# A four-block layer pair on one core: slot routing in pairs of groups, first norm partly on ScalarE, gates ahead of the scatter

## Chip, cores, metric

One core of one Trainium2 chip runs the whole program in one launch. The metric is device microseconds of that core, as the median of several executions.

## What is computed

The input `x` is 2 x 2048 x 128 in float32: 4096 tokens of 128 channels. Two layers follow each other, each a sum of two branches on a normalised input:

```python
xn = layernorm(x)                       # the first norm
x  = x + rwkv(xn) + slots(xn)           # layer 0
xn = layernorm(x)
x  = x + attn_block(xn) + moe(xn)       # layer 1
```

- `rwkv`: a second norm of `xn`, a mix of each token with the one before, products with Wk, Wv, Wr, a decaying running sum of the keys, a gate, a product with Wo.
- `slots`: `h = gelu(xn @ w1a + const)` (64 wide), `logits = h @ w2 + b2` (64 slots), the softmax over the best 8 of each token (`alpha`), sums of `xn` over tokens weighted by alpha into 64 slots per batch element, a GRU step and a small attention among the slots, and alpha times the resulting slot values.
- `attn_block`: a gated scan, attention of 16 heads over a window of 128, and a gated feed-forward of 512, each with an RMS norm and a residual.
- `moe`: a router picks 2 of 8 experts for each token, with gates that sum to 1. An expert is `gelu(ln(x) @ W1 + b1) @ W2 + b2` with 512 hidden channels.

## The kernel before, in words

Tokens are held in 32 tiles of 128 (token on the partition). Four tiles make a group (8 groups of 512 tokens), eight tiles a quarter. Each engine has its own program, written out in order by hand, and meets the others through semaphores. There is no planner: an instruction whose wait isn't met holds up all that stands behind it on its engine. Bank numbers are PSUM banks.

**Layer 0, first part.** VectorE (DVE) takes the statistics of a quarter (L1376, L1379), GpSimd (POOL) takes the root (`root`, L481), and DVE writes the normalised quarter into `XN` (L1406). `ROOTS` at the top of the file is the order in which POOL takes the roots of all norms. TensorE (PE) turns a group of XN (`xn_turn`, L617), ScalarE (ACT) copies it (`xn_turned`, L1071), PE forms the hidden product (`hidden`, L633) on output partitions 0 to 63, ACT applies the Gelu (L1079), PE forms the logits (`logits`, L642), and DVE finds the best eight (`best_eight`, L1510 to L1517), all this group by group. `LAG = 6` shifts the rwkv part behind it: ACT scales with the second root (`second_norm`, L1060) and copies the turned rows (`xh_turned`, L1084), POOL forms the difference to the token before (`difference`, L501 to L509), DVE mixes (`mix`, L1526), PE multiplies (`mix_products`, L659), and DVE does the scan and the gates (`key_sums`, `first_added`, `gated`, L1534 to L1546). Before its first difference POOL adds XN to ACC quarter by quarter (L524) and writes token ids into a staging tile `FT` (`fill`, L516), which SyncE (SP) stores to the DRAM table `x_sorted` (L389). Eight fills are needed, and each waits until the store of the one before has landed. When all alphas of a batch element are done (`alpha_start`, `alpha_finish`, L1488 to L1503), PE forms the slot sums (L668).

**Layer 1, before the attention.** DVE computes for each token where its two expert rows go (`best_two`, `positions`; the last instruction is the cast at L1743). From then on POOL scatters 64 times 128 rows of `XL` (128 channels, token id, first expert) to `x_sorted` (`sort_row`, L557). The two gates `G12` are formed by `gates` (L1747 to L1751), after `add_scan(3)` and `x2_statistics(1)`.

**The expert section.** 36 blocks of 256 rows, in a loop for each expert. Per block: SP loads `XI`, PE turns it (L1022), ACT normalises (L1357), PE multiplies up (L1035), ACT applies the Gelu (L1362), PE multiplies down (L1043) into bank 5 and 6 for the two halves t = 0 and 1. DVE reads expert and id and forms the target rows (L1941 to L1951), adds the bias from PSUM into `YB` (L1953), and POOL scatters `YB` to `y_by_choice` in DRAM (L608). DVE writes target rows and YB of a half only when the scatter of the same half of the previous block has landed (`y_sent`). PE starts the next down product when both halves of YB are written (`y_copied`).

**The end.** When all scatters have landed, SP loads both choices of each group (16 loads of 256 KB in rows of 512 bytes, L459), DVE adds each tile times its gate (64 instructions, L1959), and SP stores a group when it is done (8 stores of 256 KB, L462).

## Time and profile before

| | us |
|---|---|
| median of 3 executions | 772.0 (770.41 to 772.26) |
| the profiled execution | 770.04 |
| its span, first to last instruction | 768.3 |
| PE busy | 621.3 (81%) |
| PE weight loads | 444.3 (58%) |
| DVE busy | 525.7 (68%) |
| ACT busy | 464.0 (60%) |
| POOL busy | 420.0 (55%) |

The profile is of one execution, and its times run from the first instruction of the span. Busy times overlap across engines, so none of them is the time. The chain of waits goes back from the last instruction to whatever released it, step by step, and so says which work set the end. It gives PE 36% of the span, POOL 17%, DVE 14%, DMA 13%, ACT 5%. "issue" is time for which it shows no cause.

### The profile page before, as it was taken

The page shows a single profiled execution, that of the slowest core. Times are in us where ns is not written, and L with a number is a line of the kernel's source. Part 1 is how long each engine was busy: PE and PEld are TensorE (multiplying, and loading weights), DVE is VectorE, ACT ScalarE, POOL GpSimd, SP SyncE. Part 2 cuts the span into 40 slices and gives each one's busy share as a digit, 9 for nine tenths or more (in the row PEclk, how much of TensorE's full clock was granted, in tenths as well). Part 3 has the DMA queues.
Part 4 walks back from the last instruction along what each step waited for, and adds up shares of the span by engine and source line. Part 5 has one row for each costly group of instructions (what it writes and reads, how often), then busy time and mean ns, then how long its engine had stood idle before and what let it go on. Part 6 is the DMA issues. An engine that isn't in the chain of part 4 may idle for free.

```text
span 768.3 us, 16711 instructions
## 1 busy us (share of the span) xinstructions
PE 621.3 (81%) x5346; PEld 444.3 (58%) x5346; DVE 525.7 (68%) x1490; ACT 464.0 (60%) x1184; POOL 420.0 (55%) x398
## 2 busy tenths in 40 slices
PE   2865877877685599989989999879999999999940
PEld 1533544755443356666656666636566899998930
DVE  6839987955966779998998999645555343333328
ACT  1354142566387789998999999844332465555520
POOL 3546340670376799999999788660000254554530
PEclk9978899977798779999999999999999999999975
DMA  8145000000068956635657810020000222222239
GB/s 291 42 116 124 9 1 28 1 0 1 18 169 195 233 113 96 90 61 81 92 97 106 113 20 3 3 110 0 1 1 0 53 69 70 69 70 68 69 102 265
DMA packets 77797, 58.55 MB, mean 76 GB/s; under 512 B 6688, under 2 KB 73760, under 8 KB 77472
## 3 DMA queue, kind: packets, MB, share of 16 engines
q1 hardware_dynamic: 73312, 48.69, 29.3%
q0 software_dynamic: 4416, 8.99, 4.3%
q8 instruction: 38, 0.62, 0.4%
q14 instruction: 31, 0.25, 0.1%
HBM read 34.82 MB, written 22.83 MB: 75 GB/s over the span
## 4 chain that ended last, share of the span: by engine, by line
PE 36%; POOL 17%; DVE 14%; DMA 13%; issue 13%; ACT 5%; SPq 1%; POOLq 0%; DVEq 0%; ACTq 0%
DMA y_by_choice<-BIG,DSTI 8%; POOL x_sorted L557 6%; POOL SM L589 5%; PE PS L1014 4%; POOL R L589 4%; PE PS L923 3%; PE PS L975 3%; DMA x_sorted<-SM 3%; PE PS L976 3%; PE PS L1043 3%; PE PS L1035 2%; PE PS L913 2%; PE PS L941 2%; DVE ACC L1959 2%; PE PS L659 2%
## 5 line engine op out<-in xcount | busy, mean ns | idle before, releaser
L1289 ACT ACTIVATE SM<-PS,NM 128x128 f32<-128x128 f32 x512 | 150.2, 402 | 16.5 <-DVE NM L1860 15.7
L608 POOL DMA_INDIRECT y_by_choice<-BIG,DSTI x72 | 69.1, 959 | 154.3 <-DVE BIG L1953 145.0
L589 POOL TENSOR_TENSOR SM<-SM,M 128x512 f32<-128x512 f32 x77 | 97.3, 1273 | 9.4 <-ACT SM L1300 8.9
L1362 ACT ACTIVATE BIG<-PS,CO 128x256 f32<-128x256 f32 x144 | 63.7, 473 | 55.7 <-PE PS L1035 55.7
L1856 DVE COPY_PREDICATED PS<-M,PS 128x512 f32<-128x512 uint32 x120 | 82.9, 691 | 15.2 <-PE PS L913 12.7
L1860 DVE TENSOR_REDUCE NM<-PS 128x4 f32<-128x512 f32 x128 | 88.2, 689 | 3.4
L1300 ACT COPY SM<-PS 128x512 f32<-128x512 f32 x128 | 80.9, 634 | 3.9 <-PE PS L923 3.9
L557 POOL DMA_INDIRECT x_sorted<-BIG,PJI x64 | 66.3, 1035 | 29.8 <-issue 29.6
L481 POOL TENSOR_TENSOR RS<-VE,MH 128x8 f32<-128x8 f32 (+1 forms) x25 | 40.6, 1631 | 69.2 <-DVE VE L1400 37.3
L923 PE MATMUL PS<-M,SM 128*128 128x128 f32 x512 | 72.3, 286 | 0.0
L1043 PE MATMUL PS<-BIG 128*128 128x128 f32 x576 | 70.6, 276 | 1.3 <-DVE BIG L1953 1.3
L1035 PE MATMUL PS<-BIG 128*128 128x256 f32 x288 | 68.2, 380 | 0.7 <-ACT BIG L1357 0.7
L589 POOL TENSOR_TENSOR R<-SM,M 128x512 f32<-128x512 f32 x51 | 65.8, 1296 | 5.3 <-ACT SM L1300 5.1
L1043 PEld LDWEIGHTS PS<-BIG 128*128 128x128 f32 x576 | 67.1, 192 | 1.7 <-ACT BIG L1362 1.5
L941 PE MATMUL PS<-SM,VN 128*9 128x128 f32 x960 | 51.9, 273 | 19.1 <-issue 13.8
L923 PEld LDWEIGHTS PS<-M,SM 128*128 128x128 f32 x512 | 59.3, 146 | 8.2 <-issue 7.3
L913 PE MATMUL PS<-BIG 48*128 48x256 bf16 (+1 forms) x512 | 50.9, 279 | 7.0 <-ACT SM L1289 6.1
L1035 PEld LDWEIGHTS PS<-BIG 128*128 128x128 f32 x288 | 52.0, 190 | 6.5 <-issue 1.0
L1347 ACT ACTIVATE SM<-PS 128x512 f32<-128x512 f32 x32 | 19.0, 596 | 43.4 <-PE PS L976 43.4
L1951 DVE CAST DSTI<-DST 128x1 int32<-128x1 f32 x72 | 11.1, 154 | 48.7 <-DMA y_by_choice<-BIG,DSTI 48.7
L941 PEld LDWEIGHTS PS<-SM,VN 128*9 128x9 f32 x960 | 23.1, 89 | 35.2 <-issue 21.4
L1922 DVE SCALAR_TENSOR_TENSOR SM<-SM,PS 128x512 f32<-128x512 f32 x32 | 22.0, 687 | 29.2 <-ACT SM L1347 29.2
(299 smaller groups left out, 1304.2 us busy)
## 6 DMA issues: line engine op xcount, KB each, us to landing
x_sorted<-SM SPq DMA_DIRECT2D x7, 715.0 KB, 5.9
BIG<-x_sorted SPq DMA_DIRECT2D x37, 130.0 KB, 2.2
BIG<-y_by_choice SPq DMA_DIRECT2D x16, 256.0 KB, 5.1
BIG<-k_parts SPq DMA_DIRECT2D x28, 144.0 KB
q_parts<-SM SPq DMA_DIRECT2D x8, 384.0 KB, 2.6
k_parts<-R SPq DMA_DIRECT2D x8, 384.0 KB, 3.4
BIG<-q_parts SPq DMA_DIRECT2D x32, 96.0 KB
BIG<-k_parts SPq DMA_DIRECT2D x32, 96.0 KB
```

What stands on the lines that cost most here:

```text
L557: pool.indirect_dma_start(xs_dram, bass.IndirectOffsetOnAxis(ap=PJI[:, n // TOP, n % TOP:n % TOP + 1], axis=0), XL[:, n // TOP, :], None). ...
L589: nc.gpsimd.tensor_tensor(PC4[i % RT], PT4[i % RT], m2["maskcur"].unsqueeze(1).broadcast_to([P, HQ, P]), ALU.mult).then_inc(pc_ready, 1)
L608: pool.indirect_dma_start(y_dram, bass.IndirectOffsetOnAxis(ap=DSTI[:, t:t + 1], axis=0), YB[t], None).then_inc(y_sent[t], 16)
L913: last = mm(bank[2 * (i % 2) + a][:, b * 2 * P + lo:(b + 1) * 2 * P], QS[r][rows, hq * 2 + b, (c % 2) * P:(c % 2 + 1) * P], KS[r][rows, hq ...
L923: last = tr(bank[4 + i % 2][:, h * P:(h + 1) * P], P4[i % R3][:, h, :], ident)
L941: mm(dst, VN[:, c - 1, hh, :], PT4[i % RT][:, h, :], start=True, stop=False)
L1035: mm(bank[f][:, 0:BW], MW1[:, e, f * P:(f + 1) * P], XTS, start=True, stop=True).then_inc(up_ready, 1)
L1043: last = mm(bank[5 + t][:, 0:P], HE[:, f, t * P:(t + 1) * P], MW2[:, e, f, :], start=(f == 0), stop=(f == NF - 1))
L1289: last = A(P4[i % R3][:, h, :], PSQ[i % 2][:, h, P:2 * P], ACT.Exp, bias=NM[:, i % 2, h:h + 1])
L1300: nc.scalar.copy(PT4[i % RT], bank4[4 + i % 2]).then_inc(pts_ready, 1)
L1856: st(V.copy_predicated(cur, maskp, prev))
L1860: V.tensor_reduce(NM[:, r, :], cur, AX_X, ALU.max, negate=True).then_inc(d_ready, 1)
```

## The change

1. **Slots in pairs.** `hidden`, `logits` and `best_eight` work on two groups at once. The second group's hidden product goes to output partitions 64 to 127, so one Gelu covers both. The logits of the two groups go to banks 3 and 7. `W2S` and `B1S` are doubled over the partitions, and there are four buffers `xnT` instead of two. The loops over steps in PE, ACT and DVE become lists in a new order.
2. **First norm.** DVE normalises the first quarter alone. For quarters 1 to 3 it forms the offset `NB` = -mean * root as soon as the root is there, and ACT writes the rows. The statistics of quarters 2 and 3 stand around `constants`. The order of the roots changes.
3. **Fills.** POOL's additions to ACC are no longer interleaved with fills; fill 1 to 7 follow the differences 0 to 6.
4. **Gates.** `gates` comes right after `positions` and writes the gates into two new columns of `XL`, so the sorted rows have 132 channels instead of 130. The scatter waits for it (`rows_gated`). In the expert loop DVE picks the gate (`GAT`), adds the bias into a new tile `YT` and then multiplies into `YB`. PE now waits for `YT` (`y_biased`), no longer for `YB`.
5. **The end.** Rows of `y_by_choice` are numbered so that a partition's four rows of a group and choice are 2 KB in a row. SP issues one load of 512 KB per group, after a wait for the block that holds the group's last row of the last expert (`TH`, four small DVE operations before the feed-forward). DVE adds with two instructions of 128x512 a group, and ACT issues the stores.

```diff
-ROOTS = ([("x", 0), ("x", 1), ("xn", 0), ("x", 2), ("xn", 1), ("x", 3), ("xn", 2), ("xn", 3), ("slots", 0)]
+ROOTS = ([("x", 0), ("x", 1), ("xn", 0), ("xn", 1), ("x", 2), ("x", 3), ("xn", 2), ("xn", 3), ("slots", 0)]
...
+            y_groups = y_dram[0:TOP * NTOK, :].rearrange("(j g p t) c -> g p j (t c)", j=TOP, g=NG, t=TG)
+            for g in range(NG):
+                for t in range(BT):
+                    sp.wait_ge(y_sent[t], whole[g] * 16 + 16)
+                    sp.sem_inc(loads_seen, 1)
+                sp.dma_start(YG[g], y_groups[g]).then_inc(y_in[g], 16)
...
-                fill(q + 1)
             for i in range(NG):
                 difference(i)
-                if 5 + i < NFILL:
-                    fill(5 + i)
+                if 1 + i < NFILL:
+                    fill(1 + i)
...
+            pool.wait_ge(rows_gated, 1)
...
+                for a in range(2):
+                    last = mm(bank[2][64 * a:64 * a + 64, :], m0["w1a"], xnT[2 * (q % 2) + a], start=True, stop=True)
+                last.then_inc(h1_ready, 1)
...
+                    for a in range(2):
+                        half = slice(64 * a, 64 * a + 64)
+                        last = mm(bank[3 + 4 * a][:, t * 64:(t + 1) * 64], hT[q % 2][half, t * P:(t + 1) * P], W2S[half, :],
...
+            xn_turn(0)
+            xn_turn(1)
+            pe.wait_ge(col_ready, 2)
+            for a in range(2):
+                last = mm(bank[3][64 * a:64 * a + 64, 0:1], m0["w1b"], col_t[:, 3:4], start=True, stop=True)
+            last.then_inc(pre_mm, 1)
+            hidden(0)
+            logits(0)
+            xn_turn(2)
+            xn_turn(3)
+            xn_turn(4)
+            hidden(1)
+            xn_turn(5)
+            xh_turn(0)
+            logits(1)
+            xn_turn(6)
+            hidden(2)
+            xn_turn(7)
+            xh_turn(1)
+            logits(2)
+            mix_products(0)
+            hidden(3)
+            xh_turn(2)
+            logits(3)
+            xh_turn(3)
+            mix_products(1)
+            xh_turn(4)
+            mix_products(2)
...
-                        pe.wait_ge(y_copied, k * BT + 1)
+                        pe.wait_ge(y_biased, k * BT + 1)
...
+            def first_norm(n, q):
+
+                act.wait_ge(nb_ready, n)
+                for t in range(q * QT, (q + 1) * QT):
+                    last = A(XN[:, t, 0:C], ACC[:, t, :], ACT.Identity, bias=NB[:, t:t + 1], scale=RS1[:, t:t + 1])
+                last.then_inc(xn_quarter, 1)
...
+            first_norm(1, 1)
+            xn_turned(0)
+            xn_turned(1)
+            hidden(0)
+            first_norm(2, 2)
+            xn_turned(2)
+            xn_turned(3)
+            second_norm(0)
+            first_norm(3, 3)
+            xn_turned(4)
+            hidden(1)
+            xn_turned(5)
+            xh_turned(0)
+            second_norm(1)
+            xn_turned(6)
+            hidden(2)
+            xn_turned(7)
+            xh_turned(1)
+            second_norm(2)
+            second_norm(3)
+            hidden(3)
+            exponentials(0)
+            receptance(0)
+            xh_turned(2)
+            second_norm(4)
+            xh_turned(3)
+            receptance(1)
             exponentials(1)
+            xh_turned(4)
+            second_norm(5)
+            receptance(2)
...
+            for g in range(NG):
+                act.wait_ge(out_ready, g + 1)
+                act.dma_start(out_v[:, g * TG:(g + 1) * TG, :], ACC[:, g * TG:(g + 1) * TG, :]).then_inc(st_out, 16)
...
-                    if first == "x1" and q < 2:
+                    if (q >= 1 if first == "x" else q < 2):
                         V.scalar_tensor_tensor(out=NB[:, quarter(q)], in0=MV[:, quarter(q), 0], scalar=-1.0,
                                                in1=RS1[:, quarter(q)], op0=ALU.mult, op1=ALU.mult).then_inc(nb_ready, 1)
                     second_moments(second, q, eps, eps2)
                     if first == "x":
-                        first_norm(first, q, src)
+                        if q == 0:
+                            first_norm(first, q, src)
...
-            norm_step(0)
+            norm_step(0, False)
+            norm_step(1, False)
+            statistics("x", 2, ACC, LN_EPS)
             constants()
-            norm_step(1)
+            statistics("x", 3, ACC, LN_EPS)
...
+            norm_step(2)
+            best_eight(0)
+            norm_step(3)
+            best_eight(1)
+            alpha_start(0)
+            mix(0)
+            best_eight(2)
+            mix(1)
+            mixed_rows(0)
+            best_eight(3)
             alpha_start(1)
+            mix(2)
+            mixed_rows(1)
             alpha_finish(0)
             mix(3)
             alpha_finish(1)
-            key_sums(2)
-            first_added(2)
-            gated(2)
+            mixed_rows(2)
...
-                st(V.tensor_tensor(G12[:, 1, :], G12[:, 1, :], G12[:, 0, :], ALU.mult))
+                st(V.tensor_copy(XL[:, :, C + 2:C + 3], G12[:, 0, :].unsqueeze(2)))
+                V.tensor_tensor(XL[:, :, C + 3:C + 4], G12[:, 1, :].unsqueeze(2), G12[:, 0, :].unsqueeze(2), ALU.mult).then_inc(rows_gated, 1)
+                st.wait()
...
             positions()
+            gates()
             add_scan(3)
             x2_statistics(1)
-            gates()
...
-                    dve.wait_ge(idx_ready, k * (3 + BT) + 2)
+                    dve.wait_ge(y_copied, k * BT + 1)
+                    V.scalar_tensor_tensor(out=GAT[:, :, 0], in0=IDT[:, :, 1], scalar=float(e), in1=IDT[:, :, 2],
+                                           op0=ALU.is_equal, op1=ALU.mult).then_inc(idx_ready, 1)
+                    V.scalar_tensor_tensor(out=GAT[:, :, 1], in0=IDT[:, :, 1], scalar=float(e), in1=IDT[:, :, 3],
+                                           op0=ALU.not_equal, op1=ALU.mult).then_inc(idx_ready, 1)
+                    dve.wait_ge(idx_ready, k * (6 + BT) + 4)
                     V.tensor_tensor(DST[:, :, 1], DST[:, :, 0], IDT[:, :, 0], ALU.add).then_inc(idx_ready, 1)
-                    dve.wait_ge(idx_ready, k * (3 + BT) + 3)
+                    V.tensor_tensor(GAT[:, :, 2], GAT[:, :, 0], GAT[:, :, 1], ALU.add).then_inc(idx_ready, 1)
+                    dve.wait_ge(idx_ready, k * (6 + BT) + 6)
                     V.tensor_copy(IDT[:, :, :], IDN[:, :, :]).then_inc(idx_ready, 1)
                     for t in range(BT):
+                        dve.wait_ge(dn_ready, k * BT + (t + 2))
+                        V.tensor_tensor(YT[t], bank[5 + t][:, 0:P], B2R[:, e, :], ALU.add).then_inc(y_biased, 1)
                         dve.wait_ge(y_sent[t], k * 16 + 16)
                         V.tensor_copy(DSTI[:, t:t + 1], DST[:, t:t + 1, 1]).then_inc(idx_ready, 1)
-                        dve.wait_ge(dn_ready, k * BT + (t + 2))
-                        V.tensor_tensor(YB[t], bank[5 + t][:, 0:P], B2R[:, e, :], ALU.add).then_inc(y_copied, 1)
+                        dve.wait_ge(y_biased, k * BT + (t + 2))
+                        V.tensor_scalar(YB[t], YT[t], GAT[:, t, 2:3], None, ALU.mult).then_inc(y_copied, 1)
             for g in range(NG):
-                dve.wait_ge(y_in[g], 16 * TOP)
-                for j in range(TOP):
-                    for t in range(TG):
-                        n = g * TG + t
-                        last = V.scalar_tensor_tensor(out=ACC[:, n, :], in0=YR[g][j][:, t, :], scalar=G12[:, j, n:n + 1],
-                                                      in1=ACC[:, n, :], op0=ALU.mult, op1=ALU.add)
-                        if j == 0 or t < TG - 1:
-                            st(last)
-                    if j == 0:
-                        st.wait()
-                last.then_inc(out_ready, 1)
+                sl = slice(g * TG, (g + 1) * TG)
+                dve.wait_ge(y_in[g], 16)
+                st(V.tensor_tensor(ACC[:, sl, :], ACC[:, sl, :], YG[g][:, 0, :].rearrange("p (t c) -> p t c", t=TG), ALU.add))
+                st.wait()
+                V.tensor_tensor(ACC[:, sl, :], ACC[:, sl, :], YG[g][:, 1, :].rearrange("p (t c) -> p t c", t=TG),
+                                ALU.add).then_inc(out_ready, 1)
```

## Rows read from the trace of the kernel before

**Rows 1.** Two stretches of the span: us, busy (x count) by engine, granted clock, DMA share, GB/s.

```profile
57.60:85.40 27.80, 16.29 (x48) 7.96 (x48) 26.36 (x59) 12.36 (x22) 17.61 (x18) 0.81 0.37 91
...
640.00:740.00 100.00, 96.45 (x670) 89.16 (x669) 37.00 (x206) 56.83 (x128) 49.80 (x52) 1.00 0.24 69
```

**Rows 2.** Timeline about 57 us, POOL and DVE: start, us, engine, line, what, idle before.

```profile
56.44 0.20 POOL L516 COPY SM<-IDS 128x11 f32<-128x11 f32 x1 [3.55 <-DMA x_sorted<-SM]
57.65 3.30 DVE L1526 SCALAR_TENSOR_TENSOR BIG<-SC,CO,BIG 128x512 f32<-128x512 f32 x2 [6.94 <-POOL SC L501]
```

**Rows 3.** Timeline of 12 to 25 us, ACT and PE.

```profile
12.55 0.19 ACT L1053 ACTIVATE col_t<-RO 128x1 f32<-128x1 f32 x1
18.23 1.28 ACT L1079 ACT_TABLE_LOAD   x1 [2.30 <-DVE B1S L1474]
...
21.86 1.12 PE L617 MATMUL PS<-M,XN 128*128 128x128 f32 x4 [4.07 <-DVE XN L1406]
...
22.91 1.97 PE L633 MATMUL PS<-BIG,M 128*64 128x512 f32 x2
...
24.81 1.97 PE L642 MATMUL PS<-W2S,SM 64*128 64x64 f32 x8
```

**Rows 4.** Groups of instructions, 10 to 100 us: count, busy us, mean ns, idle before.

```profile
L481 POOL TENSOR_TENSOR RS<-VE,MH 128x8 f32<-128x8 f32 x7 | 11.5, 1648 | 13.7 <-DVE VE L1400 7.0 <-DVE VE L1420 6.7
...
L524 POOL TENSOR_TENSOR ACC<-ACC,XN 128x1024 f32<-128x1024 f32 x4 | 8.7, 2177 | 0.0
...
L1079 ACT ACTIVATE SM<-PS,B1S 64x512 f32<-64x512 f32 x8 | 5.5, 682 | 11.1 <-PE PS L633 11.1
...
L1071 ACT COPY BIG<-PS 128x512 f32<-128x512 f32 x8 | 4.7, 584 | 10.1 <-PE PS L617 10.1
```

**Rows 5.** Timeline, DVE: the last group's best eight, from L1510 up to L1488.

```profile
77.83 0.41 DVE L1510 TENSOR_TENSOR BIG<-PS,RO 128x256 f32<-128x256 f32 x1
...
79.82 1.29 DVE L1488 TENSOR_TENSOR BIG<-BIG,V 128x1024 f32<-128x1024 f32 x1
```

**Rows 6.** Chain of waits: start, us, what. ACT normalises a quarter.

```profile
148.76 3.07 ACT XN L1157 x8
```

**Rows 7.** Timeline, PE: products of four heads, on four column tiles.

```profile
305.00 0.43 PE L941 MATMUL PS<-SM,VN 128*9 128x128 f32 x8
```

**Rows 8.** Timeline of 206 to 213 us: the gates, the next scaling.

```profile
206.07 0.17 DVE L1747 TENSOR_SCALAR G<-G 128x32 f32<-128x32 f32 x1
...
206.67 0.19 DVE L1751 TENSOR_TENSOR G<-G 128x32 f32<-128x32 f32 x1
...
212.80 1.65 ACT L1194 ACTIVATE BIG<-XN,cst,RS 128x128 f32<-128x128 f32 x4 [2.13 <-POOL RS L481]
```

**Rows 9.** Timeline at the start of the feed-forward, DVE.

```profile
507.17 0.69 DVE L1922 SCALAR_TENSOR_TENSOR SM<-SM,PS 128x512 f32<-128x512 f32 x1 [0.96 <-ACT SM L1347]
```

**Rows 10.** Timeline of the expert section, POOL and DVE.

```profile
610.49 0.95 POOL L608 DMA_INDIRECT y_by_choice<-BIG,DSTI  x1 [0.30 <-issue]
...
611.10 0.32 DVE L1944 TENSOR_SCALAR DST<-IDT 128x2 f32<-128x2 f32 x1
...
655.22 0.15 DVE L1951 CAST DSTI<-DST 128x1 int32<-128x1 f32 x1 [1.67 <-DMA y_by_choice<-BIG,DSTI]
...
656.40 0.96 POOL L608 DMA_INDIRECT y_by_choice<-BIG,DSTI  x1 [1.10 <-DVE BIG L1953]
...
741.32 0.96 POOL L608 DMA_INDIRECT y_by_choice<-BIG,DSTI  x1 [2.10 <-DVE BIG L1953]
```

**Rows 11.** Timeline of the end, SP and DVE.

```profile
743.64 12.53 SPq L459 DMA_DIRECT2D BIG<-y_by_choice  x16
747.65 18.02 DVE L1959 SCALAR_TENSOR_TENSOR ACC<-BIG,G,ACC 128x128 f32<-128x128 f32 x64 [7.12 <-DMA BIG<-y_by_choice]
```

**Rows 12.** Stretches, columns as in rows 1: large weight rows, and the loads at the end.

```profile
510.00:512.00 2.00, 2.00 (x4) 0.72 (x4) 0.00 (x0) 0.00 (x0) 2.00 (x2) 0.57 1.01 434
754.00:756.00 2.00, 0.00 (x0) 0.00 (x0) 1.97 (x9) 0.00 (x0) 0.00 (x0) 0.50 1.21 291
```

170 lines of the change are left out of this document (72 added, 98 removed).

## Prediction

> **What bounds the kernel now.** I read the chain of waits first, from the start to 110 us. It runs through the stores of the id table, one after another: POOL's fill waits 3.55 us for the store before it, and DVE's first `mix` at 57.65 us has idled 6.94 us for POOL [rows 2]. From there to 85.4 us DVE is busy 26.36 of 27.80 us [rows 1], so this stretch is DVE's queue and nothing else; at 85.4 us both the slot sums and the last half of layer 0 follow. Then I read the scatter's surroundings: ACT waits 2.13 us for POOL's root, and POOL takes that root after six scatters [rows 8]. So POOL's queue sets the start of what follows. In the expert section the timeline shows one loop of waits for half t = 1: its landing (655.22 us), the bias add, the next scatter (656.40 us), 1.18 us after the landing; a landing takes 2.3 us or more from the issue (741.32 us to SP's 743.64 [rows 10, 11]), on average 2.5. That makes 3.7 us a block, and from the second block's scatter to the 36th's there are 34 steps of 3.85 us. PE is busy 96.45 of 100 us of this [rows 1], so it has the same period, and is a bound beside it. Last the end: SP's loads start at 743.64 us, DVE begins at 747.65 us and takes 18.02 us [rows 11], and 2.6 us later the span ends at 768.3 us.
>
> **Early part: what it gives.** In front of `mix(0)` there are now four things on DVE: best eight of pair 0 and 1, `alpha_start(0)`, and POOL's first difference. I follow the path with slow-level PE times, since the trace shows these there.
> - ACT is free at 12.74 us [rows 3]. It writes quarter 1, by the row of the same loop in layer 1 some 3.1 to 3.2 us [rows 6]: 16.0. Copy of group 0, 0.58 [rows 4]: 16.6. PE turns group 1, 1.12 [rows 3], ACT copies: 18.4.
> - The hidden pair on PE. One product takes 1.97 [rows 3]; two, on column halves, between 1.97 and 3.94. I take 1.97, because eight instructions of 128 columns on column tiles take 0.43 us together [rows 7], where four transpositions of 128 columns take 1.12 [rows 3]: 20.4. Table load 1.28 [rows 3] and Gelu 0.68 [rows 4]: 22.4.
> - The logits of two groups: 1.97 to 3.94; nothing shows two row halves side by side at this size, and the weight loads are the longer part, so I take 3.94: 26.4. Best eight of one group takes 1.99 [rows 5], of a pair 3.9: 30.3.
> - Meanwhile ACT writes quarter 2 (to 25.6). Groups 2 and 3 are turned and copied from 26.4 on, 2 x 1.7: 29.8. ACT then has `second_norm(0)` (1.64, as in [rows 8] for the same form) and quarter 3 (3.2) ahead of the copy of group 4: 35.3. This is what the change queues up: PE waits for that copy with group 5. Turn 5 and turned XH 0, 2.2: 37.5; logits of pair 1, 3.94: 41.4. Best eight 3.9 and `alpha_start` 1.29 [rows 5]: 46.6.
> - POOL: the root of quarter 3 comes after `best_eight(0)` and ends at about 32.7 (1.65 [rows 4]); four additions of 2.18 [rows 4], the last two behind ACT's quarters, end at 41.5. No fill stands between them now, the first difference ends at 42.6. So `mix(0)` starts at 46.6, held by DVE and PE, not by POOL.
>
> Before it was 57.65. But only four groups have had their best eight, where five had before: 1.99 us more remain. The dense stretch of rows 1 follows in both. Gain 57.65 - 46.6 - 2.0 = 9.1 us. Taken off DVE are also 24 instructions of the norm, but before `mix(0)` DVE now has holes, so they pay only through this. The fills cost nothing: seven stores of some 6 us start at about 46 us, and the scan of layer 1 that needs them begins after 150 us; if they were late, it would be seen there. Bounds: if POOL alone held it, `mix(0)` starts at 42.6 (13 us gained); if both products of a pair run one after the other, and ACT's list (Gelu of pair 3, exponentials with a table load, then `receptance(0)`) makes DVE wait in the dense stretch, 5 us are left.
>
> The Trainium skill's page TensorEngine Tiling (Key Properties) says that different tiles load and multiply in parallel, and that a change of tiling mode drains the engine. The rows of the heads agree for column tiles. By the rule the logits would be halved too, some 2 us per pair, and the sum would be 4 us better, less the drains, which no row here prices.
>
> **Gates ahead of the scatter.** `gates` takes from 206.07 to 206.86, 0.8 us [rows 8]. With one more copy of the same size and a wait, the first scatter starts 1.0 us later. Queued behind it: POOL's six scatters, the root, and ACT, which already waits for that root. So 1.0 us goes through: -1.0. Bounds 0.7 to 1.4. The wider rows (528 bytes for 520) change neither count nor queue: nothing.
>
> **Block thresholds.** Four small DVE operations (some 0.9 us) before the feed-forward, where DVE idles 0.96 us for ACT [rows 9]: nothing, at most 0.3. SP's eight value loads stand ahead of a load that goes out 80 us later: nothing.
>
> **Expert section.** 36 blocks. DVE gains per block three tiny operations (0.16 to 0.2 each) and two products of 128x128, and YB of half 0 is later by some 0.9 us. The loop of half 1 keeps its shape: landing, cast, one operation on 128x128 (now the product, SBUF to SBUF, some 0.27, for the add from PSUM, 0.29), scatter. PE waits for YT, which needs no landing, so it is freed from one stall of 1.3 us. By this POOL's scatter of half 0 starts about 2.6 us after the turned block and half 1 1.26 us later, which is just when the landing lets it. I cost it at 0, between -1.5 and +3 us.
>
> A single-input DVE operation on SBUF is stretched from 0.17 to 0.32 us and ends at 611.42, with POOL's scatter instruction at 611.44 [rows 10]. The new products run in just such places. By the row the hold is in the last third of POOL's 0.96 us and would cost up to 0.3 us in some blocks. The Trainium skill, SBUF — State Buffer (SBUF: two separate sides), says that DVE and GpSimd hold a shared port pair for a whole instruction, and that a fast-mode DVE operation keeps GpSimd from writing descriptors; held for the whole 0.96 us, that is the second rival below.
>
> **The end.** The thresholds let a group's load start as soon as the last expert's blocks with its rows are through. Worked out from the given inputs, expert 7 has 144 rows, 11 to 21 in each group of 512 tokens, so one block, the 36th. Every group waits for the last block, and all loads start when they did before, at 743.6. What stays is the larger rows and the shorter DVE work. 4.19 MB came at 291 GB/s in rows of 512 bytes; weight rows of many KB come at 434 [rows 12]. For 2 KB I take 380: 11.0 us instead of 14.4. DVE's first group was there 4.0 us after the first issue [rows 11], of which its 512 KB took 1.8, so data flows from 745.8 and the loads end at 756.8; the stores, which now go out beside them from ACT, take about 1.7 us of the same DMA engines until then: 758.5. DVE's two additions of the last group 1.3, store 2.6: 762.7. DVE itself needs 8 x 1.3 = 10.4 us instead of 18.0 and is no bound any more. Gain 768.3 - 762.7 = 5.6. Bounds: 290 GB/s stays, end 766 (2.4 gained); no contention, 760 (8.3).
>
> **Sum** for the profiled execution: 768.3 - 9.1 + 1.0 + 0 - 5.6 = 754.6 of span, 756.3 with the 1.7 us around it (770.04 - 768.3). The median of the runs is 2 us above that execution: 772.0 - 13.7 = 758.3, I say 758.
>
> **Rivals.**
> 1. Tiles run side by side in the logits too, or PE gets to its faster level: `mix(0)` at the POOL bound. 13 us early, the rest as above: 754. For it: rows 7. Against it: nothing shows row halves of 64.
> 2. Slower: the block becomes longer. Place: YB's product is held until POOL's scatter of the other half is through, then POOL's own 0.79 us, in turn. From the copy of the ids to YB of half 0 is 1.8 us, 0.2 held by the scatter before, 0.79 to the next scatter, 0.96 held, 0.27 product: 4.04 us a block; with the three small operations held as well (0.15 us each at half of the blocks) 4.3. Blocks without late landings take 3.73 now. From 4.1 us a block on it eats the gain: (4.1 - 3.73) x 36 = 13.3. At 4.3 it is 20.5 us: 779. For it: row 611.10. Against it: other small copies beside POOL's instruction keep their 0.17 us.
> 3. ACT is the early bound: its norms and its list push the pairs. Early gain 4 to 5 only: 763.
> 4. The loads at the end gain next to nothing, because the stores take their share: 761.
>
> **Chances.** The forecast with its own spread (753 to 762) 0.55, rival 1 0.15, rival 3 0.13, rival 4 0.07, rival 2 0.10, of which 0.04 stays below the old time. Range for 8 in 10: 751 to 766. A difference under 0.3% (2.3 us) can't be told from none: faster 0.91, same 0.03, slower 0.06.
>
> **What would show it.** Right: first `mix` at 44 to 49 us, with the idle time before it charged to DVE's own queue or PE, and the slot sums at about 76; first scatter 1 us later relative to the end of `positions`; scatters of half 1 every 3.7 to 3.8 us; eight loads starting within 0.5 us of the last landing, all after it; 14 to 16 us from the first load to the last addition. Wrong: loads ahead of the last landing (then expert 7 isn't in one block), blocks of 4 us, `mix(0)` waiting for POOL, or PE's hidden pair taking 3.9 us.

## The result, and the profile after

The changed kernel takes 751.0 us (median of 4, 749.1 to 752.8) against 771.4 us (median of 4) for the kernel before: ratio 0.9735, 95% interval 0.9707 to 0.9763. In a later group of runs the ratio was 0.9773 (0.9749 to 0.9797). It is faster by 2.3 to 2.7%, as forecast, but by 20 us where 13.7 were forecast, and it ends just below the range of 751 to 766.

The profiled execution has a span of 748.5 us for 768.3 before, 19.8 us less. Where it went, by the start of the same instruction in both (before, after):

| point | before | after | gained so far |
|---|---|---|---|
| first `mix` | 57.65 | 40.46 | 17.2 |
| first slot sum | 85.45 | 70.90 | 14.6 |
| cast of the positions | 202.40 | 187.59 | 14.8 |
| first row scatter | 203.55 | 189.64 | 13.9 |
| `scan(5)`, behind POOL's root | 216.99 | 203.83 | 13.2 |
| first y scatter | 605.37 | 592.90 | 12.5 |
| 72nd y scatter | 741.32 | 725.89 | 15.4 |
| end | 768.3 | 748.5 | 19.8 |

So early part 14.6 (forecast 9.1), middle -1.7 (forecast -1.0), a further 0.7 lost on the way, expert section 2.9 (forecast 0), end 4.4 (forecast 5.6).

The early part, timeline of PE: start, us, engine, line, what, idle time before. The first row is the hidden product of a pair, the other two are its logits.

```profile
18.10 1.97 PE L645 MATMUL PS<-BIG,M 128*64 128x512 f32 x4 [0.36 <-ACT BIG L1107]
20.86 1.98 PE L657 MATMUL PS<-W2S,SM 64*128 64x64 f32 x16 [0.79 <-ACT SM L1115]
...
33.46 1.98 PE L657 MATMUL PS<-W2S,SM 64*128 64x64 f32 x16
```

Both halves of a pair take what one group took [rows 3]; the clock column reads 1.00 from 20 to 40 us in both profiles. The same stretch on ACT, DVE and POOL:

```profile
18.07 1.28 ACT L1115 ACT_TABLE_LOAD   x1
20.12 0.69 ACT L1115 ACTIVATE SM<-PS,B1S 128x512 f32<-128x512 f32 x1 [0.77 <-PE PS L645]
```

```profile
35.48 0.76 DVE L1564 TENSOR_TENSOR BIG<-PS,RO 128x256 f32<-128x256 f32 x2 [8.39 <-PE PS L657]
...
39.17 1.36 DVE L1541 TENSOR_TENSOR BIG<-BIG,V 128x1024 f32<-128x1024 f32 x1
40.46 2.41 DVE L1584 SCALAR_TENSOR_TENSOR BIG<-SC,CO,BIG 128x512 f32<-128x512 f32 x2
```

```profile
28.77 8.57 POOL L535 TENSOR_TENSOR ACC<-ACC,XN 128x1024 f32<-128x1024 f32 x4
37.31 1.02 POOL L512 TENSOR_TENSOR SC<-BIG 128x512 f32<-128x512 f32 x1
```

`mix` at 40.46 follows its own queue without idling (39.17 + 1.36); 6.94 us of waiting for POOL [rows 2] are gone. What is late now is the logits of pair 1: DVE idles 8.39 us for them. POOL's first difference is done at 38.3, as no fill stands in it.

The middle: DVE's gates behind the cast of the positions, then POOL's six scatters and ACT's wait for the root behind them, which was 2.13 us [rows 8].

```profile
187.59 0.20 DVE L1803 CAST PJI<-PJ 128x64 int32<-128x64 f32 x1
187.70 0.17 DVE L1807 TENSOR_SCALAR G<-G 128x32 f32<-128x32 f32 x1
...
188.39 0.21 DVE L1812 TENSOR_TENSOR BIG<-G 128x32 f32<-128x32 f32 x1
...
192.88 1.23 DVE L1826 TENSOR_TENSOR_SCAN SM<-BIG,R 128x512 f32<-128x512 f32 x1
...
196.39 0.69 DVE L1852 TENSOR_TENSOR R<-SM,R 128x512 bf16<-128x512 f32 x1
```

```profile
189.64 1.22 POOL L568 DMA_INDIRECT x_sorted<-BIG,PJI  x1 [15.17 <-issue]
...
192.42 1.20 POOL L568 DMA_INDIRECT x_sorted<-BIG,PJI  x1 [0.30 <-issue]
...
196.44 1.46 POOL L568 DMA_INDIRECT x_sorted<-BIG,PJI  x1 [0.30 <-issue]
197.92 1.69 POOL L492 TENSOR_TENSOR RS<-VE,MH 128x8 f32<-128x8 f32 x1
```

```profile
199.64 1.65 ACT L1241 ACTIVATE BIG<-XN,cst,RS 128x128 f32<-128x128 f32 x4 [3.71 <-POOL RS L492]
```

The end: SP issues eight loads from 728.22 us on, all after the last landing; DVE's first and last addition; and two stretches of the transfer (columns as in rows 1).

```profile
728.22 2.26 SPq L468 DMA_DIRECT2D BIG<-y_by_choice  x4
730.74 2.29 SPq L468 DMA_DIRECT2D SM<-y_by_choice  x4
```

```profile
731.84 0.69 DVE L2040 TENSOR_TENSOR ACC<-ACC,BIG 128x512 f32<-128x512 f32 x1 [6.73 <-DMA BIG<-y_by_choice]
...
743.91 0.69 DVE L2042 TENSOR_TENSOR ACC<-ACC,SM 128x512 f32<-128x512 f32 x1
```

```profile
732.00:734.00 2.00, 0.00 (x0) 0.00 (x0) 1.93 (x4) 0.00 (x0) 0.00 (x0) 0.50 0.97 337
738.00:740.00 2.00, 0.00 (x0) 0.00 (x0) 1.69 (x4) 0.00 (x0) 0.00 (x0) 0.50 1.07 388
```

From SP's first load to the end it is 20.3 us (24.7 before). Between its first and its last addition DVE waits 1.7 us in all, and it is no bound beside the DMA's 337 to 388 GB/s, stores included (291 before [rows 12]).

### The profile page after: what moved, and what is told of

It reads as the page before. It is cut to its first block, busy times and chain, and to the rows that moved or that the text cites. A ratio compares the mean times of both kernels' runs of the same rounds, so it can differ in the third digit from the quotient of the medians.

```text
span 748.5 us, 16917 instructions
## 1 busy us (share of the span) xinstructions
PE 610.4 (82%) x5348; PEld 438.2 (59%) x5348; DVE 537.5 (72%) x1606; ACT 469.5 (63%) x1204; POOL 421.0 (56%) x398
## 4 chain that ended last, share of the span: by engine, by line
PE 40%; DVE 15%; POOL 13%; issue 12%; DMA 11%; ACT 7%; SPq 1%; POOLq 0%; DVEq 0%; ACTq 0%
DMA y_by_choice<-BIG,DSTI 9%; POOL x_sorted L568 6%; PE PS L952 4%; PE PS L1043 4%; POOL SM L600 4%; PE PS L1004 3%; PE PS L942 3%; PE PS L1005 3%; PE PS L970 3%; POOL R L600 2%; PE PS L674 2%; PE PS L820 2%; PE PS L971 2%; PE PS L1072 2%; PE PS L1064 2%
## 5 line engine op out<-in xcount | busy, mean ns | idle before, releaser
L1336 ACT ACTIVATE SM<-PS,NM 128x128 f32<-128x128 f32 x512 | 150.2, 402 | 15.4 <-DVE NM L1922 14.6
L970 PE MATMUL PS<-SM,VN 128*9 128x128 f32 x960 | 51.6, 274 | 19.0 <-issue 13.2
L970 PEld LDWEIGHTS PS<-SM,VN 128*9 128x9 f32 x960 | 22.6, 89 | 35.0 <-issue 22.0
L1004 PE MATMUL PS<-SM,M 128*128 128x512 f32 x64 | 35.6, 639 | 6.4 <-DVE BIG L1998 6.4
```

The costliest lines, as they stand in the source:

```text
L970: mm(dst, VN[:, c - 1, hh, :], PT4[i % RT][:, h, :], start=True, stop=False)
L1336: last = A(P4[i % R3][:, h, :], PSQ[i % 2][:, h, P:2 * P], ACT.Exp, bias=NM[:, i % 2, h:h + 1])
```

## Experiments

The runs came in four groups (`e1`, `e2`, `e4`, `e5`; `c_after`, `e3`, `e9`, `e10`; `e6`, `e7`, `e8`, `e12`; `e13` to `e15`), each on one chip with runs of the kernel before, and the ratios below are to those. The changed kernel is 0.9735 in its first runs and 0.9773 as `c_after`, so a difference under 0.004 between two groups says nothing. What an edit moves is read from the same instruction in the profiles.

**How far one profile carries.** The changed kernel again.

> The changed kernel itself, unedited, beside the three kernels run with it: their yardstick on this chip. Expected 0.9735 of the kernel before, as measured first (0.971 to 0.977).

Ratio 0.9773; its profiled span is 752.3 us instead of 748.5. Columns as in rows 1: the stretches of 85 to 105 and 105 to 120 us of the first profile, and the second of the two in this one.

```profile
85.00:105.00 20.00, 13.47 (x44) 6.66 (x44) 17.34 (x31) 7.61 (x17) 6.50 (x7) 0.91 0.19 54
105.00:120.00 15.00, 10.62 (x61) 7.28 (x59) 10.13 (x21) 3.39 (x8) 0.56 (x1) 1.00 0.11 37
```

```profile
105.00:120.00 15.00, 12.01 (x39) 6.08 (x38) 9.62 (x20) 3.40 (x8) 0.56 (x1) 0.77 0.01 2
```

PE had the 1.2 GHz level for part of that stretch (the granted clock is 0.50 in each microsecond from 111 to 117), and the first steps of layer 1 come 4 to 6 us later with the same code, the later ones 3 to 4. So I use a difference of the whole span only with the points in between; the terms above (up to 72 us, 187 to 204 us, the expert section, the end) lie outside that stretch.

**The logits of a pair.** `e1`: the two loops in `logits` exchanged, so that four products of one half come before four of the other. `e15`: two and two. (A product is two instructions in the trace, hence x16 for eight products.)

```diff
-for t in range(TG):
-    for a in range(2):
+for a in range(2):
+    for t in range(TG):
```

> The changed kernel with one edit: in `logits` the four products of one half of a pair are issued first, then the four of the other half, instead of in turns. Same work, same result. In the changed kernel eight products of a pair take 1.98 us, as long as the four of one group took before. Theory 1 (a product on rows 0 to 63 and its neighbour in the queue on rows 64 to 127 run side by side): in this order only one pair of neighbours is left, a pair of groups takes 3.5 to 3.94 us, the first `mix` starts at 43.5 to 45 us instead of 40.5, and the whole kernel is 2.5 to 4.5 us slower (753.5 to 755.5). Rival A (the halving is due to something else, such as the clock or a cheaper form of the product): the pair stays at 2.0 us and the time within 1 us. Rival B (the pair takes 3.9 us, but the waits of VectorE for ScalarE behind the first `mix`, 2.45 us each, cover it): `mix` at 44 us, the slot sums and the time less than 1.5 us later.

> The changed kernel, logits issued two products of one half, two of the other, and so on. With halves in turn of one product the pair takes 1.98 us, with four products of each half after another 2.88. Theory 1 (the engine takes up work for the idle half from some four weight loads, two products, back in the queue): 1.98 to 2.3 us a pair, the first `mix` within 0.4 us of the changed kernel's, time within 1 us. Rival (only neighbours run side by side): 2.9 to 3.5 us a pair, `mix` 2 to 3 us later.

PE's logits of pair 0 in `e1`, and of pairs 0 and 1 in `e15`:

```profile
20.73 2.88 PE L657 MATMUL PS<-W2S,SM 64*128 64x64 f32 x16 [0.79 <-ACT SM L1115]
```

```profile
21.29 2.03 PE L656 MATMUL PS<-W2S,SM 64*128 64x64 f32 x16 [0.79 <-ACT SM L1114]
33.95 2.03 PE L656 MATMUL PS<-W2S,SM 64*128 64x64 f32 x16
```

Half after half takes 2.88 us, less than the 3.5 expected and more than 1.98; two and two 2.03. In `e1` the records overlap: what by its spacing is the second half's first weight load starts at 21.64 us, 0.1 us after the fifth of the first half's eight, so it is taken up three to four loads ahead of its turn (a load every 0.21 us). `mix` starts 2.1 us later and every later point 1.9 to 2.4; ratio 0.9795 (0.9772 to 0.9818). Theory 1 holds, with this run-ahead, which I had not expected; `e15` has a ratio of 0.9739 (0.9708 to 0.977) and all points within 0.5 us of the changed kernel. Rivals A and B fall.

**PE in the expert loop.** `e2`: PE waits for `YB` again.

```diff
-pe.wait_ge(y_biased, k * BT + 1)
+pe.wait_ge(y_copied, k * BT + 1)
```

> The changed kernel with one edit: in the expert section TensorE waits, ahead of each half's down products, for the gated rows YB of the block before, as it did before the change, and not for the biased rows YT, which need no landed store. Theory 1 (the 2.9 us that the expert section gained come from TensorE no longer waiting for what needs a landing): some waits of 0.5 to 1.5 us at the down products come back, and the section from the first scatter to the 72nd is 2.5 to 4 us longer (135.5 to 137); because YB is now one product later than before the change, it could be up to 6 us. Kernel 753.5 to 757. Rival (the section gained because fewer landings were late, or by the clock of TensorE): no idle time of TensorE at the down products, section 132.5 to 133.5 us, time within 1 us.

Ratio 0.9808 (0.9781 to 0.9836). First to last y scatter 135.70 us, against 132.99 in the changed kernel, 132.79 in `c_after` and 135.95 before. Groups of PE instructions at the down products (line, shapes, count, busy us, mean ns, idle before), in the changed kernel and in `e2`:

```profile
L1072 PE MATMUL PS<-BIG 128*128 128x128 f32 x560 | 68.3, 275 | 0.0
```

```profile
L1072 PE MATMUL PS<-BIG 128*128 128x128 f32 x569 | 71.3, 278 | 1.2 <-DVE BIG L2036 1.2
```

The one edit costs 2.7 us. Only 1.2 us show as idle time; PE's busy time is 2.2 us longer over the section (132.39 for 130.19), so part of the wait stands inside the modelled matmuls.

The size is that of the section's whole gain, but the places differ. Counted from the first scatter, the 71st comes at 132.89 us before, 131.61 in the changed kernel and 134.44 in `e2`; from there to the 72nd it is 3.06, 1.38 and 1.26 us. So of the section's 2.96 us, 1.3 are gained over the blocks and 1.7 in the one step at the end. There the kernel before waits for a landing that comes 3.6 us after its scatter (736.52 us), where 2.5 is the median. DVE at the last half, before and in the changed kernel:

```profile
740.14 0.15 DVE L1951 CAST DSTI<-DST 128x1 int32<-128x1 f32 x1 [2.67 <-DMA y_by_choice<-BIG,DSTI]
```

```profile
724.75 0.15 DVE L2034 CAST DSTI<-DST 128x1 int32<-128x1 f32 x1 [0.66 <-DMA y_by_choice<-BIG,DSTI]
```

`e5`, with the loop of before, has this late landing too (3.5 us); `e13`, with the same loop but rows of 528 bytes, has not, its last step is 1.69 us, and its section takes 134.50. So the late landing is worth 1.1 (3.6 less 2.5) to 1.4 us (3.06 less 1.69), and the new loop gains 1.5 us on `e13`. Why it is late stays open. PE's wait costs more in `e2` than it can have cost before, as YB is one product later there. No run has the old loop with PE freed, so how much of these 1.5 us is PE's wait is not shown.

**The fills.** `e3`: the fills between the additions again.

```diff
     nc.gpsimd.tensor_tensor(ACC[:, quarter(q), :], ...).then_inc(xn_added, 1)
+    fill(q + 1)
 for i in range(NG):
     difference(i)
-    if 1 + i < NFILL:
-        fill(1 + i)
+    if 5 + i < NFILL:
+        fill(5 + i)
```

> The changed kernel with one edit: the fills of the id table stand between GpSimd's additions again (each waits for the store of the one before), as before the change. In the changed kernel the additions end at 37.31 us and the first difference at 38.3, 2.1 us ahead of the first `mix` at 40.46. Theory 1 (the moved fills are a needed part of the early gain: with them between, four waits for stores of some 6 us each hold the first difference): first difference at 48 to 50 us, `mix` behind it, some 8 to 10 us later than in the changed kernel, kernel 6 to 10 us slower than it (757 to 761). Rival A (the chain of fills costs at the first `mix` but VectorE's dense stretch behind it absorbs half): 3 to 5 us slower. Rival B (the pairs alone carry the gain): within 1.5 us of the changed kernel.

Ratio 0.9895 (0.9863 to 0.9927), 11 us slower than `c_after` beside it, 1 us more than expected. POOL at the third addition, and DVE's first `mix`:

```profile
35.85 0.20 POOL L527 COPY SM<-IDS 128x11 f32<-128x11 f32 x1 [2.65 <-DMA x_sorted<-SM]
36.00 2.18 POOL L535 TENSOR_TENSOR ACC<-ACC,XN 128x1024 f32<-128x1024 f32 x1
```

```profile
47.10 3.30 DVE L1585 SCALAR_TENSOR_TENSOR BIG<-SC,CO,BIG 128x512 f32<-128x512 f32 x2 [6.71 <-POOL SC L512]
```

`mix` comes 6.6 us later (8 to 10 expected), `mix(4)` 9.2, the first slot sum 7.7, and the cast of the positions 13.2. So at the slot sums the fills are half of the early gain of 14.6. Theory 1. What is lost behind the slot sums has no run of its own.

**The norm's rows.** `e10`: DVE writes all four quarters again, ACT none.

```diff
-if (q >= 1 if first == "x" else q < 2):
+if first == "x1" and q < 2:
...
-    if q == 0:
-        first_norm(first, q, src)
+    first_norm(first, q, src)
...
```

> The changed kernel with one edit: the rows of quarters 1 to 3 of the first norm are written by VectorE again (24 instructions of some 0.27 us), not by ScalarE (24 of 0.40). Theory 1 (ScalarE's rows matter through VectorE's queue ahead of the first best eight): VectorE's statistics and constants move 2.2 us per quarter, the roots of quarters 2 and 3 come 2 to 4 us later, the first `mix` 1 to 3 us later and the kernel 1 to 3 us slower (752 to 754). Rival A (the norm is covered either way, since VectorE idles 8.39 us for the logits of pair 1, and ScalarE, which gets 9.5 us free, brings them earlier): `mix` 0 to 2 us earlier, kernel within 1.5 us or up to 2 us faster. Rival B: the constants, now later, hold the bias of Gelu and with it the whole chain: 3 to 5 us slower.

Ratio 0.9779 (0.9757 to 0.9802), the same as `c_after`. The logits of pair 1 come 3 us earlier, but POOL's additions end later and hold `mix`:

```profile
32.62 0.76 DVE L1560 TENSOR_TENSOR BIG<-PS,RO 128x256 f32<-128x256 f32 x2 [0.41 <-PE PS L657]
...
40.59 3.30 DVE L1580 SCALAR_TENSOR_TENSOR BIG<-SC,CO,BIG 128x512 f32<-128x512 f32 x2 [3.06 <-POOL SC L512]
```

`mix` 0.1 us later, slot sums 1.6. Rival A: ScalarE's rows are worth 1 us or so and nothing that the times can tell.

**Each part alone.** `e5`: the kernel before with changes 1 to 3; `e6`: with changes 4 and 5.

> The kernel before, with the early part of the change alone: groups in pairs, ScalarE's norm quarters, the fills behind the differences. Gates, expert loop, loads and stores as before. Theory 1 (the early part is worth what the slot sums moved by, and nothing of it is lost later): 14 us, 771.4 - 14 = 757.5 (756 to 759). Rival A (part of the 14.5 us is given back in layer 1, where ScalarE and GpSimd meet otherwise): 759.5 to 762. Rival B (the feed-forward's 1.3 us more in the changed kernel belong to the early part, by TensorE's clock): 758.5 to 759.5 with the middle at full gain.

> The kernel before with the late parts of the change alone: gates into the rows ahead of the scatter, gated rows in the expert loop, thresholds, loads in 2 KB rows, stores by ScalarE's queue; the early part as before. Theory 1 (early and late parts add up): the early part alone took 12.6 us off the profiled span and the whole change 19.8, so this one takes off 7: 761.5 of span (760 to 763); gates +0.9 at the first scatter, expert section -2.7 to -3, behind the last landing -4.4. Rival A (the middle costs by where GpSimd's scatters fall against VectorE's operations, so it differs without the early shift): 0.7 us either way, first scatter to the scan that waits for the root is 7.5 us of scatters as before the change, not 8.3. Rival B (the parts do not add up, since the faster end needs the early one or the reverse): off by over 2 us.

`e5`: ratio 0.9813 (0.9791 to 0.9835), 756.1 us, span 755.7; the time is theory 1's, but slot sums are 13.9 us earlier and the last y scatter only 12.3, so some is given back, as in rival A. `e6`: ratio 0.9931 (0.9905 to 0.9957), span 761.7, as expected. 12.6 and 6.6 us add up to 19.2 of 19.8. Two rows were not expected. In `e6` the first `mix` is 2.5 us earlier than before, at 55.16. And `e5`, which has no gates ahead of the scatter, still loses 1.5 us from the first scatter to `scan(5)`. POOL's fourth to sixth scatter of `e5`, and the DVE operations that begin just ahead of the fourth and the sixth:

```profile
193.67 1.94 POOL L558 DMA_INDIRECT x_sorted<-BIG,PJI  x1 [0.30 <-issue]
195.91 0.96 POOL L558 DMA_INDIRECT x_sorted<-BIG,PJI  x1 [0.30 <-issue]
197.18 1.47 POOL L558 DMA_INDIRECT x_sorted<-BIG,PJI  x1 [0.30 <-issue]
```

```profile
193.62 1.22 DVE L1811 TENSOR_TENSOR_SCAN SM<-BIG,R 128x512 f32<-128x512 f32 x1
...
197.14 0.68 DVE L1837 TENSOR_TENSOR R<-SM,R 128x512 bf16<-128x512 f32 x1
```

A scatter that starts 0.05 us after a DVE operation with both inputs in SBUF is longer by 0.98 us (operation of 1.22) or 0.5 (of 0.68). Before, the fourth scatter started 0.04 us after the scan and took 0.96, and the scan 1.29. In the changed kernel it is the sixth, beside L1852; the third, which starts 0.32 us into L1820 (0.69), takes 1.20. The first six scatters together took 7.52 us before, 8.25 or 8.26 in eight kernels with the gates ahead (7.78 in `e3`), 9.02 in `e5`. The Trainium skill, SBUF — State Buffer (Who interferes with whom), says that the order of issue decides which of DVE and GpSimd waits; these rows agree, though with starts 0.04 us apart they no longer tell which was issued first. It also infers that a two-input operation does not hold up the writing of descriptors; these rows speak against that. `e9` and `e12` (below), whose code is the same here, differ in the order: in `e9` the fourth scatter starts at 190.69 us, 0.06 behind the operation, and takes 1.45, and in `e12` it starts 0.06 ahead of it and takes 0.95:

```profile
193.29 0.95 POOL L571 DMA_INDIRECT x_sorted<-BIG,PJI  x1 [0.30 <-issue]
```

```profile
193.35 0.68 DVE L1855 TENSOR_TENSOR SM<-SM 128x512 bf16<-128x512 f32 x1
```

The sixth of `e3` is such a case too (0.98 us, 0.06 ahead). Nothing was run that takes the operation away, so the cause is argued from these times.

**The row width.** `e13`: the kernel before with `XW = C + 4`, the two columns unused.

> The kernel before with one edit: rows of 132 instead of 130 numbers in the table of sorted rows (528 bytes instead of 520), the two added columns unused. Theory 1 (the row width sets how fast the fills' stores land, and before the change these stores hold the first `mix`): stores land in 4.8 to 5.0 us instead of 5.9, the first `mix` 2 to 3 us earlier (55.0 to 55.5 instead of 57.65), all of layer 0 behind it 3 us earlier, kernel 2 to 3.5 us faster than before. Rival A (the earlier `mix` of the kernel with the late parts comes from something else, such as the loads of the parameters): stores at 5.9, no change. Rival B (gained at the fills, but lost at the row scatter and block loads, 1.5% more bytes): within 1 us.

DMA issues of the fills (count, KB each, us to landing), before and in `e13`:

```profile
x_sorted<-SM SPq DMA_DIRECT2D x7, 715.0 KB, 5.9
```

```profile
x_sorted<-SM SPq DMA_DIRECT2D x7, 726.0 KB, 4.7
```

Larger stores land 1.2 us sooner; `mix` at 55.09, later points 2.5 to 4.8 us earlier, ratio 0.9971 (0.995 to 0.9991). Theory 1, and the 2.5 us of `e6`. In the changed kernel the fills have left the path, so it adds nothing there. Why 528 bytes store faster than 520 stays open.

**The end.** `e7`: y rows of 512 bytes, sixteen loads. `e8`: stores issued by SP behind the loads.

```diff
-sp.dma_start(YG[g], y_groups[g]).then_inc(y_in[g], 16)
+for j in range(TOP):
+    src = y_dram[j * NTOK + g * GW:j * NTOK + (g + 1) * GW, :].rearrange("(t p) c -> p t c", p=P)
+    sp.dma_start(YG[g][:, j, :].rearrange("p (t c) -> p t c", t=TG), src).then_inc(y_in[g], 16)
```

> The changed kernel, with the rows of y ordered as before: sixteen loads of 256 KB in rows of 512 bytes instead of eight of 512 KB in rows of 2 KB. VectorE's sixteen additions stay. Theory 1 (the row size gives the rate): 4.19 MB at some 290 GB/s take 14.4 us instead of the 12 or so of the changed kernel; from the last landing to the end 22.5 to 24 us (20.3), kernel 2 to 4 us slower (753 to 755 on the first chip). Rival A (what the end gained came from VectorE's shorter work and the row size gives nothing): within 1 us. Rival B (16 issues, of 0.6 us each on SP, delay the later loads): data arrives at the rate of the issues, end at 24 us or more.

> The changed kernel with the eight stores of the output issued by SP behind its loads, as before the change, not by ScalarE. Theory 1 (all loads are issued within some 5 us, before the first sum is ready at 733.3, so the queue makes no difference): time within 1 us, from the last landing to the end 20 to 20.8 us. Rival A (two queues share the DMA engines otherwise than one: without ScalarE's queue the stores do not get ahead of the loads, loads end sooner and the last store is no later): 0.5 to 2 us faster. Rival B (SP's stores wait behind each other): 1 to 2 us slower.

From SP's first load to the end: 23.7 us in `e7`, 20.9 in `e8`, 20.3 in the changed kernel, 21.2 in `c_after`; ratios 0.979 (0.9757 to 0.9823) and 0.9771 (0.9738 to 0.9804). So 2.5 to 3.4 us of the end's 4.4 are the row size together with the number of loads, which no run parts; the rest, by subtraction, is DVE's shorter work, and the queue of the stores is nothing. Within 4.6 us of the first issue `e7` has moved some 0.83 MB (194 and 219 GB/s in two stretches of 2 us), the changed kernel 1.1 MB, and afterwards 297 to 346 GB/s against 337 to 388.

**Better orders.** `e4`: POOL's root of quarter 1 of `x2` after two scatters. `e9`: that, and early: PE takes `logits(1)` right behind `hidden(1)`, ACT `first_norm(3, 3)` and Gelu of pair 1 ahead of the copy of group 4 and `second_norm(0)`, POOL `difference(0)` ahead of the last addition.

```diff
-for q in range(1, 4):
-    for n in range(6 * (q - 1), 6 * q):
+for q, lo, hi in ((1, 0, 2), (2, 2, 12), (3, 12, 18)):
+    for n in range(lo, hi):
         sort_row(n)
     root("x2", q)
```

> The changed kernel with one edit: GpSimd takes the root of quarter 1 of x2 after two of the row scatters instead of six (the second after twelve and the third after eighteen as before). In the changed kernel the root ends at 199.6 us and ScalarE has waited 3.71 us for it (2.13 before the change), VectorE 5.96 us behind it (4.34). Theory 1 (GpSimd's queue sets what follows from there): the root ends at about 194, ScalarE waits for nothing or for VectorE's numbers only, the scan that began at 203.8 begins 3 to 5 us earlier, and the kernel is 2.5 to 4.5 us faster than the changed one (746.5 to 748.5). Rival A (the wait moves: the second root, now behind ten scatters in a row, comes after its numbers and holds ScalarE): 0 to 1.5 us faster. Rival B (the next bound of layer 1, TensorE or ScalarE, has no slack of its own): scan earlier by 4, phase end earlier by under 1.

> The changed kernel with the root of quarter 1 of x2 after two scatters, and a new early order: TensorE takes the logits of pair 1 right behind its hidden product, ScalarE writes quarter 3, then Gelu of pair 1, then the rest (second norm 0 after it), GpSimd takes the first difference ahead of the last addition. In the changed kernel VectorE idles 8.39 us for these logits, which end at 35.4 us; they could end at 32.2. Theory 1 (TensorE's and ScalarE's order sets the first `mix`): logits of pair 1 end at 32 to 32.5, best eight from 32.3, `mix` at 37 to 38 (40.46), slot sums 2 to 3 us earlier, kernel 2 to 3 us faster than with the earlier root alone, 6 to 7.5 faster than the changed one. Rival A (GpSimd's differences 1 and 2 or ScalarE's second norms, now later, hold the second or third `mix`): `mix` 3 us earlier, slot sums under 1 us, kernel 4 to 5 us faster than the changed one. Rival B: the turned XH 0, now behind the logits, holds the first difference: `mix` at 39 or later.

`e4`: ratio 0.9718 (0.9694 to 0.9741), span 744.2. ACT no longer waits for the root:

```profile
194.75 1.65 ACT L1241 ACTIVATE BIG<-XN,cst,RS 128x128 f32<-128x128 f32 x4
```

From `scan(4)` to `scan(5)` 7.14 us, 10.95 in the changed kernel: 3.8 gained, and kept to the end (span 4.3 less). The ratio alone would not settle it: it is 0.0017 below the 0.9735 of the first runs and 0.0055 below `c_after`. `e9`: ratio 0.967 (0.9647 to 0.9692), against 0.9773 for `c_after` beside it. That is 7.9 us, a little more than the 6 to 7.5 expected. `mix` starts at 37.16, as expected; slot sums are 5.2 us earlier, where 2 to 3 were expected, and nothing was run for the rest. DVE's best eight of pair 1:

```profile
32.32 0.76 DVE L1567 TENSOR_TENSOR BIG<-PS,RO 128x256 f32<-128x256 f32 x2 [5.38 <-PE PS L660]
```

**The thresholds.** `e12` is `e9` with experts 3 and 7 exchanged in all their parameters, so that the one with 13 blocks is the last. `e14` cuts SP's loop of block loads in addition, so that the group loads go out between.

```diff
+order = [0, 1, 2, 7, 4, 5, 6, 3]
...
 def arr(name):
-    return np.asarray(inp[name])
+    v = np.asarray(inp[name])
+    return v[order] if name in by_expert else v
```

> The kernel with the earlier root and the earlier logits, and the experts 3 and 7 exchanged in the order of their parameters, so that the expert with 3254 rows (13 blocks) is the last and the one with 144 rows (1 block) is the fourth. The result is the same. In the changed kernel all eight loads wait for the last landing, because every group of 512 tokens has rows in the only block of expert 7. Theory 1 (the thresholds work where the last expert has many blocks): seven of the eight loads start before the last landing, some 5 to 6 us apart (one or two blocks each), only the last one after it; then VectorE is the bound: its 16 additions of 0.69 us start 3 us before the last landing and take 11 us, the last store 3.9; from the last landing to the end 11 to 13 us instead of 20.3, kernel 7 to 9 us faster than with both orders of before (near 0.956 of the kernel before). Rival A (the early loads, 3.7 MB, disturb the landings and block loads of the expert section): the section from first to last scatter 2 us or more longer, net 4 to 6 us. Rival B (ScalarE and SP wait for something else at the end): all loads start at the end as in the changed kernel, no gain.

> The kernel with the earlier root, the earlier logits and the big expert last, and SP's loop of block loads cut at six of the thresholds: the load of group g is issued two blocks after its last row's block, between the block loads, groups 6 and 7 behind them as before. Two more small operations of VectorE form the cuts. Theory 1 (SP's own queue held the loads back until the end, and the burst made the last landings late): six loads spread over the last 12 blocks, 7 us apart; the last two landings late by under 1 us together instead of 4.4; first scatter to last 133 to 134.5 us instead of 136.5; kernel 2 to 3.5 us faster than the one with the burst (733.5 to 735 of span, ratio near 0.956). Rival A (a load of 512 KB beside a scatter makes each landing late by 1 us or more wherever it goes): the section stays at 136 us or more and nothing is gained. Rival B (the group loads delay the block loads behind them on the same queue, and TensorE waits for rows): the section longer by 4 to 6 us.

`e12`: ratio 0.9593 (0.956 to 0.9625), the lowest of all. From the last y scatter to the end 12.5 us (22.6 in the changed kernel, 23.1 in `e9`), as in theory 1, and DVE works without a pause. But seven loads start together near the end, and in the last block DVE waits for the landings of the block before, which come 5.9 and 5.6 us after their scatters:

```profile
714.55 2.26 SPq L468 DMA_DIRECT2D BIG<-y_by_choice  x4
717.07 11.29 SPq L468 DMA_DIRECT2D SM<-y_by_choice  x4
```

```profile
721.64 0.15 DVE L2037 CAST DSTI<-DST 128x1 int32<-128x1 f32 x1 [3.14 <-DMA y_by_choice<-BIG,DSTI]
...
723.43 0.15 DVE L2037 CAST DSTI<-DST 128x1 int32<-128x1 f32 x1 [1.25 <-DMA y_by_choice<-BIG,DSTI]
```

First to last scatter takes 136.5 us (132.6 in `e9`), as in rival A; counted from the first scatter, the two kernels are within 0.6 us of each other up to the 69th, so the order of the experts isn't the cause. SP's own loop is a second gate: it stands ahead of the group loads in the queue, whatever the thresholds say. `e14` opens it and gains nothing: 140.7 us from first to last scatter, ratio 0.9618 (0.9591 to 0.9646), which can't be told from `e12`'s. PE's group at the turn of a block:

```profile
L1060 PE MATMUL PS<-M,BIG 128*128 128x128 f32 x72 | 14.2, 280 | 5.4 <-DMA BIG<-x_sorted 5.3
```

Both rivals: PE waits for rows behind the group loads (B), and DVE waits 47.0 us for landings in the section, 34.7 in the changed kernel (A).

## Why the prediction was right in sign and wrong in size

- **Bound of the early part**: right. With the fills between, POOL holds `mix` (`e3`); without, DVE's queue behind PE does, and POOL is done 2.1 us ahead of it.
- **Logits of a pair, 3.94 us**: the step that failed. The two row halves run side by side and the pair takes 1.98, twice on the path to `mix(0)`: 3.9 us. The prediction named side by side by the Trainium skill, TensorEngine Tiling (Key Properties), and as rival 1, with a chance of 0.15, and `e1` shows how it depends on the order of issue. POOL's bound of 42.6 was too late as well: it hangs on the best eight of pair 0 through the root of quarter 3, which ends at 28.8 instead of 32.7, and its first difference is done at 38.3. No drain shows: the turn of group 2 starts at 22.77, 0.07 us ahead of the logits' modelled end. The hidden pair was taken at 1.97 and took 1.97, but with some luck: the rows it was taken from have weights nine columns wide.
- **Gelu's table load behind the hidden pair**: it ran beside PE at 18.07 us, and the Gelu ended at 20.8 instead of 22.4: 1.6 us. These two and small terms (best eight of a pair 3.7 for 3.9) make `mix` 6.1 us earlier than my 46.6. Given back up to the slot sums: 2.6 us, where I had 2.0. So 14.6, not 9.1. Rival 3 (ACT's norms as the bound) is refuted in its size; `e9` shows that ACT's and PE's order did cost 3 us, and `e10` that the norm rows themselves gave next to nothing.
- **Gates ahead of the scatter, 1.0 us**: 0.9 at the first scatter. That it goes through to ACT was right (`e4`), but 0.74 us of longer scatter instructions came on top, so 1.7.
- **Wider rows, nothing**: wrong as a statement (`e13`: 2.6 us for the kernel before), without effect on the sum.
- **Thresholds**: right; all eight loads come after the last landing, as expert 7 has one block.
- **Expert section, 0 within -1.5 to +3**: it gained 2.9. The prediction had freed PE of one stall of 1.3 us and set it against the longer DVE chain. Some 1.5 us of it are the new loop (against `e13`), and 1.1 to 1.4 are one late landing in the profile of before, which the sum did not hold; that it came on top is luck. `e2` shows that in the new loop PE's wait is worth 2.7 us. Rival 2 did not occur: the section takes 132.6 to 133.4 us in every kernel with the new loop and PE's wait for `YT` (`e6` and `e9` too), save the two whose group loads start within it (`e12`, `e14`).
- **End, 5.6 us**: 4.4 (3.5 in the second profile). The rate was near the 380 GB/s that I took only at its best, and the last store took 3.9 us behind the last addition, not 2.6. The prediction's own terms (758.5 + 1.3 + 2.6) add up to 762.4, not 762.7.

Early +5.5, expert +2.9, end -1.2, middle -0.7, and 0.7 lost between `scan(5)` and the expert section make 5.8 of the 6.1 us by which the span was under my 754.6. The other 0.3 lie between the slot sums and the positions (14.6 and 14.8, before rounding 14.55 and 14.81). These last two are smaller than what two profiles of one kernel differ by, and no run explains them.

## What to carry over

Where two small products can run on different row halves of the array, put them in turns within two of each other; issued half after half they lose half of the gain (2.88 us against 1.98, and 3.94 for twice one group's 1.97). When an edit frees one engine from a wait on a landing, price it by the period of the loop, not by the idle time that the profile shows. Before crediting an edit with a section's gain, compare the two profiles step by step: nearly half of this one was a single late landing. Before crediting an earlier trigger, look at what stands ahead of the triggered step in its own queue.
